# One attention batch and four places of an expert stage, rearranged among four engines

**Profile.** One profiled execution on the slowest core, in us unless ns is written; L12 is line 12 of the kernel. 1 busy time (PEld: TensorE's weight loads), 2 busy tenths in 40 slices (PEclk: granted clock), 3 DMA queues, 4 the chain that ended last, 5 costly groups with the idle time before them and its releaser, 6 DMA issues.

```text
span 317.2 us, 6111 instructions
## 1 busy us (share of the span) xinstructions
PE 274.9 (87%) x2509; PEld 131.6 (41%) x2509; DVE 183.1 (58%) x346; ACT 190.8 (60%) x222; POOL 140.3 (44%) x97
## 2 busy tenths in 40 slices
PE   1779999989776998978588989799999999999974
PEld 1744434256453564645455223235233523244323
DVE  3174687768765866748778647453771066262144
ACT  1032718298577778787485586684677467665710
POOL 1005221959995859854982222430533122230220
PEclk9999999999799999999789999999999999999999
DMA  7999971010001000000000000000100010001001
GB/s 172 278 348 350 213 112 38 0 36 2 0 3 34 3 0 2 2 3 2 0 2 2 1 2 0 2 0 11 24 1 0 2 33 2 0 1 35 0 2 33
DMA packets 18263, 13.90 MB, mean 44 GB/s; under 512 B 7836, under 2 KB 17438, under 8 KB 18236
## 3 DMA queue, kind: packets, MB, share of 16 engines
q1 hardware_dynamic: 13588, 9.06, 12.5%
q10 hardware_dynamic: 4648, 4.46, 5.0%
HBM read 11.68 MB, written 1.05 MB: 40 GB/s over the span
## 4 chain that ended last, share of the span: by engine, by line
PE 53%; POOL 14%; DVE 12%; issue 8%; ACT 5%; DMA 5%; SPq 2%; POOLq 0%; DVEq 0%
PE ps L1768 16%; POOL xs L1275 10%; PE ps L1748 7%; DMA xs<-x_dram 5%; PE ps L1750 4%; PE ps L1337 4%; PE ps L1531 3%; PE ps L1785 3%; PE ps L1778 2%; PE ps L1550 2%; DVE xs L1123 1%; PE ps L1367 1%; PE ps L1454 1%; POOL stats L1214 1%; PE ps L1504 1%
## 5 line engine op out<-in xcount | busy, mean ns | idle before, releaser
L1275 POOL TENSOR_TENSOR xs<-xs 128x1024 f16<-128x1024 f32 x32 | 69.6, 2193 | 17.0 <-ACT xs L632 14.3
L1307 POOL TENSOR_TENSOR xs<-xs 128x1024 f32<-128x1024 f32 x11 | 26.2, 2382 | 60.1 <-DVE xs L1123 60.1
L1123 DVE TENSOR_TENSOR xs<-ps,xs 128x512 f32<-128x512 f32 x30 | 19.3, 685 | 43.6 <-PE ps L1768 33.5
L694 ACT ACTIVATE xs<-ps,b_sb 128x1024 f32<-128x1024 f32 x32 | 33.9, 1110 | 15.9 <-PE ps L1751 15.9
L619 ACT ACTIVATE xs<-ps 128x1024 f16<-128x1024 f32 x32 | 32.9, 1027 | 10.1 <-PE ps L1531 10.0
L1748 PE MATMUL ps<-FA,WA 128*128 128x512 f16 x128 | 33.4, 381 | 4.3 <-ACT xs L632 1.5
L632 ACT ACTIVATE xs<-ps 128x1024 f32<-128x1024 f32 x32 | 32.9, 1027 | 5.7 <-POOL xs L1275 5.7
L931 DVE TENSOR_REDUCE mpart<-ps 128x1 f32<-128x512 f32 x48 | 31.4, 688 | 8.3 <-PE ps L1504 8.3
L1337 PE MATMUL ps<-xs,G 128*64 128x512 f32 (+1 forms) x160 | 31.4, 518 | 3.1 <-DMA xs<-x_dram 3.1
L1768 PE MATMUL ps<-xs,w_sb 128*64 128x512 f32 x128 | 30.8, 603 | 0.0
L694 ACT ACTIVATE QA<-ps,b_sb 128x1024 f32<-128x1024 f32 x16 | 17.0, 1111 | 14.8 <-PE ps L1751 14.6
(11 more groups left out here) (228 smaller groups left out, 556.2 us busy)
## 6 DMA issues: line engine op xcount, KB each, us to landing
xs<-x_dram ACTq DMA_DIRECT2D x3, 1024.0 KB, 17.4
xs<-x_dram SPq DMA_DIRECT2D x3, 1024.0 KB, 19.0
w1f<-w_dram SPq DMA_DIRECT2D x2, 512.0 KB, 16.1
out_dram<-h_tok SPq DMA_DIRECT2D x3, 256.0 KB
wf_sb<-wf_dram SPq DMA_DIRECT2D x1, 630.0 KB
xs<-x_dram SPq DMA_DIRECT2D x1, 576.0 KB, 8.9
xs<-x_dram ACTq DMA_DIRECT2D x1, 576.0 KB, 11.1
KA<-ktab_dram SPq DMA_DIRECT2D x4, 128.0 KB, 12.0
```

The lines of the kernel that those rows point to most:

```text
L694: nc.scalar.activation(hid(x), banks(2 * (x % 2), 2), ACT.Gelu, bias=b1_sb[:, n:n + 1], scale=1.0 / WSCALE).then_inc(gelu_done, 1)
L1123: nc.vector.tensor_tensor((eterm if p else esum)[:, part], ps[:, 4 + k, :], wspread[:, p % 2, part], ALU.mult).then_inc(term_ready, 1)
L1275: nc.gpsimd.tensor_tensor(Plo[:, t % PART_RING, :], P32[:, t % P_RING, :], Phi[:, t % PART_RING, :], ALU.subtract).then_inc(plo_done, 1)
L1307: nc.gpsimd.tensor_tensor(esum, esum, eterm, ALU.add).then_inc(sum_ready, 1)
```

**Timings so far.**

| what | before |
|---|---|
| median of 3 runs | 321.68 us (319.09 to 321.96) |
| the profiled execution | 318.98 us, span 317.2 us |
| busy: PE, ACT, DVE, POOL | 274.9, 190.8, 183.1, 140.3 us |
| shares of the chain that ended last: PE, POOL, DVE, issue, ACT, DMA | 53%, 14%, 12%, 8%, 5%, 5% |
| POOL low parts (L1275), 32 of 128x1024 | 69.6 us, 2193 ns each |
| low parts in that chain | 10% of the span |

**Computes.**

```python
h = concat([cls_tok, patches(x) @ W.T])                          # 4 x 1025 x 64
n = layernorm(h)
Q, K, V = n @ Wq.T + bq, n @ Wk.T + bk, n @ Wv.T + bv
h = h + softmax(Q @ K.T / 8 + bias) @ V                          # bias: cosines of |i - j|
n = layernorm(h)
w = softmax(top2(n @ Wg + bg))                                   # dense over 8 experts, 6 zeros
h = h + sum_e w[:, e] * (gelu(n @ W1[e] + b1[e]) @ W2[e] + b2[e])
```

**Change tried.** The low parts of the last batch from tile 3 on, and that of the last tile of the batch before, are made by DVE, with a semaphore of their own; POOL makes tiles 0, 1 and 2 and then the reciprocal root of the second norm. The values of the last batch are projected before the last tile of the batch before. The class rows are made among the first scores of the batch, the class sums in the first expert step behind `hidden(0, 1)`. In the expert stage, (1) `fold_sum` of the first three batches multiplies a float16 high and low part of `esum`, which DVE makes in the place of `eterm` (`split_sum`), by a float16 matrix; the last batch keeps float32. (2) The transposed weights of the second batch move from the last step of the first to the first step of the second. (3) Squares, variance and scaling of the third norm come a step later. (4) The class token's output is taken ahead of the third term of the last batch. Declarations of the new buffer and semaphores are left out, and indentation is cut by eight.

```diff
@@ -78,6 +78,7 @@
 eterm = later(own + 2 * AD + 2 * AE + SEQ, SEQ)
+esplit = eterm.bitcast(F16).rearrange("p (g n) -> p g n", g=2)
 ic = sb("ic", [128, 2 * 128])
@@ -339,15 +344,24 @@
           ((2, 3), (4, 5), (6, 7, 8), (9, 10), (11, 12, 13), (14, 15), (), ()))
-KEY_AT = (2, 2, 1, 1)
-CLASS_AT = (4, 4, 3, 3)
+KEY_AT = (2, 2, 1, 2)
+CLASS_AT = (4, 4, 3, 4)
 GATE_PARTS = [slice(TILES * q, TILES * q + TILES) for q in range(B)] + [slice(B * TILES, ALL)]
...
-LAST_SIDE = {2: "class rows", 4: "class scores", 6: "first norms"}
+LAST_SIDE = {4: "class scores", 6: "first norms"}
+LOW_ON_VECTOR = {(2, 7), (3, 3), (3, 4), (3, 5), (3, 6), (3, 7)}
+def low_of(b, t):
+    n = b * TILES + t + 1
+    by_vector = sum(divmod(k, TILES) in LOW_ON_VECTOR for k in range(n))
+    return (plo_vector, by_vector) if (b, t) in LOW_ON_VECTOR else (plo_done, n - by_vector)
@@ -623,12 +637,14 @@
                 project_queries_hi(B, batch_cols(B - 1), SEQ)
-            elif b == B - 1 and t == 0:
-                values_hi(B - 1)
+            elif b == B - 1 and t == 3:
+                square(N2, 128, TILES)
             elif b == B - 1 and t == TILES - 1:
...
-            act.wait_ge(plo_done, b * TILES + t + 1)
+            if b * TILES + t >= P_RING:
+                act.wait_ge(*low_of(*divmod(b * TILES + t - P_RING, TILES)))
             nc.scalar.activation(P32[:, t % P_RING, :], banks(2 * (t % 2), 2), ACT.Exp).then_inc(exp_done, 1)
@@ -641,8 +657,8 @@
                 class_key(b + 1)
-            if b == B - 1 and t == 2:
-                square(N2, 128, TILES)
+            if b == B - 2 and t == TILES - 1:
+                values_hi(B - 1)
             elif b == B - 1 and t == 5:
@@ -699,14 +715,15 @@
                 take_weights(0)
-                square(N2 + 2, 128, TILES)
             elif u == 3:
                 take_norm(1)
-            elif u == 7:
-                take_weights(1)
             if u in (2, 4, 6, 7):
                 copy_spread(0, min(u // 2 - 1, 2) if u < 7 else 3)
+            if u == 2:
+                square(N2 + 2, 128, TILES)
             return
+        if u == 0 and b == 1:
+            take_weights(1)
         if u == 0 and b < B - 1:
@@ -745,6 +762,7 @@
     nc.vector.tensor_tensor(fold[:, :], ic[:, 0:D], ic[:, D:2 * D], ALU.add).then_inc(ident16_set, 1)
+    nc.vector.tensor_tensor(fold16[:, :], ic[:, 0:D], ic[:, D:2 * D], ALU.add).then_inc(ident16_set, 1)
     for a in range(2):
@@ -918,7 +936,7 @@
     def class_key_rows(b):
-        dve.wait_ge(side_full[0], side(b, "key", 0))
+        dve.wait_ge(side_full[0], side(b, "key", 0) + (b == B - 1))
         if b:
@@ -954,7 +972,7 @@
-        dve.wait_ge(side_full[0], side(B - 1, "key", 0) + 1)
+        dve.wait_ge(side_full[0], side(B - 1, "row", 0) + 1)
         nc.vector.tensor_reduce(mcls[:, 0:2], ps[:, 6:8, :], AX_X, ALU.max).then_inc(rows_max, 1)
@@ -1030,6 +1048,18 @@
+    def low_part(b, t):
+        dve.wait_ge(exp_done, b * TILES + t + 1 + SCORE_RING)
+        dve.wait_ge(lo_used, b * TILES + t + 1)
+        nc.vector.tensor_tensor(Plo[:, t % PART_RING, :], P32[:, t % P_RING, :], Phi[:, t % PART_RING, :],
+                                ALU.subtract).then_inc(plo_vector, 1)
+    def low_parts(b, first, last):
+        for t in range(first, last):
+            if (b, t) in LOW_ON_VECTOR:
+                low_part(b, t)
@@ -1062,31 +1092,44 @@
         split_class_key(b + 1)
+        low_parts(b, TILES - 1, TILES)
...
     second_centre(0)
+    class_row_maxima()
     class_key_rows(B - 1)
-    class_row_maxima()
     norm_variance(N2, 128, TILES)
+    low_parts(B - 1, 3, 4)
     second_scale(0)
+    low_parts(B - 1, 4, 5)
     second_centre(1)
+    low_parts(B - 1, 5, 6)
...
     nc.vector.tensor_tensor(diagonal(Pzl), Pz32[:, :].rearrange("p (b t) -> p b t", b=B), diagonal(Pzh), ALU.subtract).then_inc(cq_split, 1)
+    low_parts(B - 1, 6, 7)
     norm_again(0)
+    low_parts(B - 1, 7, TILES)
     gate_ranks(0)
+    norm_variance(N2 + 1, 128, TILES)
+    normalise(B - 1)
...
     nc.vector.scalar_tensor_tensor(mine, ps[0:B, 7, 0:D], rcls[:, :], mine, ALU.mult, ALU.add).then_inc(cq_added, 1)
-    normalise(B - 1)
     gate_weights(0)
-    norm_variance(N2 + 1, 128, TILES)
     second_scale(1)
+    def split_sum(b):
+        dve.wait_ge(sum_ready, (b + 1) * (PAIRS - 1))
+        nc.vector.tensor_copy(esplit[:, 0, :], esum).then_inc(sum_hi, 1)
+        dve.wait_ge(sum_hi, b + 1)
+        nc.vector.tensor_tensor(esplit[:, 1, :], esum, esplit[:, 0, :], ALU.subtract).then_inc(sum_lo, 1)
@@ -1115,7 +1158,11 @@
         dve.wait_ge(pair_done, b * PAIRS + p + 1)
-        if p > 0 and not (b == 0 and p == 1):
+        if p == 0 and b:
+            dve.wait_ge(sum_lo, b)
+        elif p == 1 and b:
+            dve.wait_ge(fold_done, b)
+        elif p > 1:
@@ -1127,10 +1174,11 @@
                 second_centre(2)
-            elif u == 1:
+            elif u == 2:
                 norm_variance(N2 + 2, 128, TILES)
...
                 norm_again(1)
+            elif u == 4:
                 second_scale(2)
@@ -1156,8 +1204,6 @@
                 class_bias()
-            elif u == 7:
-                class_token()
@@ -1166,8 +1212,14 @@
                     add_tokens(b - 1)
+                if u == 6 and b == B - 1:
+                    class_token()
                 term(b, u // 2 - 1)
+            if u == 1 and b == B - 1:
+                split_sum(b - 1)
             beside(b, u)
+            if u == 1 and 0 < b < B - 1:
+                split_sum(b - 1)
@@ -1243,8 +1295,6 @@
-    pool.sem_inc(plo_done, P_RING)
@@ -1269,6 +1319,8 @@
         for t in range(first, last):
+            if (b, t) in LOW_ON_VECTOR:
+                continue
             pool.wait_ge(exp_done, b * TILES + t + 1 + SCORE_RING)
@@ -1294,9 +1346,9 @@
         low_parts(b, 0, TILES)
-    low_parts(B - 1, 0, 2)
+    low_parts(B - 1, 0, 3)
     rstd(N2, 128, TILES)
-    low_parts(B - 1, 2, TILES)
+    low_parts(B - 1, 3, TILES)
     gate_power(0)
@@ -1518,6 +1570,8 @@
         pe.wait_ge(ckey_lo, b + 1)
+        if b == B - 1:
+            pe.wait_ge(rows_max, 1)
         own(b, "key", 0)
@@ -1552,7 +1606,7 @@
     def values_low(b, t):
-        pe.wait_ge(plo_done, b * TILES + t + 1 + P_RING)
+        pe.wait_ge(*low_of(b, t))
         for i in range(TILES):
@@ -1591,6 +1645,8 @@
                     project_queries_keys(B, SEQ)
+                elif b == B - 1:
+                    class_rows()
                 scores(b, 3)
@@ -1625,14 +1681,12 @@
                 first_scores(b + 1)
+                if b == B - 2:
+                    project_values(B, TILES, 128)
         if more:
...
             transposed(B, TILES, 128)
-        elif b == B - 2:
-            project_values(B, TILES, 128)
-        elif b == B - 1:
-            class_sums()
         values_low(b, TILES - 1)
@@ -1661,7 +1715,7 @@
-        pe.wait_ge(side_free[0], side(B - 1, "key", 0))
+        pe.wait_ge(v_lo, B)
         pe.wait_ge(side_free[1], side(B - 1, "row", 1))
@@ -1708,9 +1762,7 @@
-        if what == "class rows":
-            class_rows()
-        elif what == "class scores":
+        if what == "class scores":
             pe.wait_ge(mcls_ready, B)
@@ -1782,14 +1834,20 @@
             to = ps[:, bank, D * i:D * i + D]
-            nc.tensor.matmul(to, esum[:, 128 * i:128 * i + 128], fold[:, :], start=True, stop=False)
+            if b < B - 1:
+                for g in range(2):
+                    nc.tensor.matmul(to, esplit[:, g, 128 * i:128 * i + 128], fold16[:, :], start=(g == 0), stop=False)
+            else:
+                nc.tensor.matmul(to, esum[:, 128 * i:128 * i + 128], fold[:, :], start=True, stop=False)
             nc.tensor.matmul(to, wT[:, cols(b, 128 * i, 128)], B2A[:, :], start=False, stop=False)
...
-        if u == 1:
+        if u == 0:
+            class_sums()
+        elif u == 1:
             pe.wait_ge(cq_added, 1)
@@ -1809,7 +1867,7 @@
             pe.wait_ge(spread_copied, 3)
-            transposed_weights(1)
+            spread_weights(0, 3)
@@ -1817,7 +1875,9 @@
         if u == 0:
-            if c < B:
+            if b == 1:
+                transposed_weights(1)
+            elif c < B:
                 transposed_norm(c)
@@ -1828,7 +1888,7 @@
         elif u == 2:
-            pe.wait_ge(sum_ready, b * (PAIRS - 1))
+            pe.wait_ge(sum_lo, b)
             fold_sum(b - 1)
@@ -1878,9 +1938,9 @@
                 beside_experts(b, u)
-            if b == 0 and u == 7:
+            if b == 1 and u == 0:
                 pe.wait_ge(wT_copied, 2)
-                spread_weights(0, 3)
+                transposed_norm(2)
```

More of the change, by code:

```diff
@@ L89, in build @@
         fold = sb("fold", [128, D])
+        fold16 = sb("fold16", [128, D], F16)
         wp_sb = sb("wp_sb", [128, 3 * D])
@@ L242, in build @@
         plo_done = sem("plo_done")
+        plo_vector = sem("plo_vector")
         hi_used = sem("hi_used")
@@ L289, in build @@
         sum_ready = sem("sum_ready")
```

(6 more changed lines are left out.)

**Predicted.** Low parts were taken to bound the last attention batch, PE the expert stage; 6 + 4.5 + 2.1 + 1.8 + 1 - 1 = 14.4 us, less 1 us for waits coming up behind, gave 308.3 us, 303.5 to 315.

**Effect.** New time over old: 0.9647, so faster.

| what | after |
|---|---|
| median of 4 runs | 309.29 us (308.18 to 310.71) |
| the kernel before, 4 runs | 320.85 us (319.09 to 321.96) |
| ratio, 95% interval | 0.9647 (0.9574 to 0.972), faster |
| the profiled execution | 310.39 us, span 308.6 us |

The medians differ by 11.6 us, the two profiled executions by 8.6 us: the one before (318.98 us) was faster than each of the four timed runs, and the one after was among the longer, with a mean granted TensorE clock of 0.972 where the two runs of 308.2 us had 0.989 and 0.994. The traces account for the 8.6 us; what the other 3 us are, no trace shows.

What follows compares the result with a forecast made beforehand.

Steps and rivals of the forecast that it cites:

- The ring of low parts: Last attention batch: POOL's low parts and root hold ACT; five low parts on DVE save about 6 us.
- A low part on VectorE: Last attention batch: a DVE subtraction of 1024 columns takes about 1.4 us, less than ACT's 2.1 us a tile.
- The rival: Last attention batch, expert folds: DVE slow beside POOL, only waits moved, about 323 us; 0.04 within 1%, 0.02 slower.
- The fold of the expert sum back into tokens: Expert stage: two float16 products instead of one float32 save 1.5 us a fold, 4.5 us in three.
- The transposed weights: Expert stage: moving the second batch's transposed weights takes away a wait of 2.1 us.
- The later squares of the third norm: Expert stage: squares taken later free ACT for gelu, a gain of 1 us.
- The later scaling of the third norm: Expert stage: scaling of the third norm a step later; the prediction's sum has no term for it.
- The class token: Expert stage, last batch: taking it earlier removes a wait of 2.2 us, of which 1.8 us is counted.
- The opening of the expert stage: Normalising and third variance ahead of the first gate weights, class sums no longer covering that wait: 1 us lost.
- The sum: Whole kernel: gains and loss add to 14.4 us; less 1 us for waits behind, 308.3 us.
- new waits: Whole kernel: 1 us taken off the gain for waits that come up behind.

**Why the prediction was right in the sum, and where steps of it missed.**

The change took the kernel from 320.85 to 309.29 us; 308.3 had been predicted, within 303.5 to 315. The main cause is the last attention batch, where the float32 exponentials wait in a ring of two for the low parts: from the copy of the last row of maxima to the last exponential it fell from 29.9 to 22.1 us, 3.7 us of it by making low parts on VectorE and 4.0 by the new order of small steps. With this part and the class sums alone the kernel took 312.98 us, 7.1 us below the 320.11 of before in the same comparison. The second cause is the float16 fold, 4.9 us in the timed comparison with float32 put back (314.21 us).

- **The ring of low parts, foreseen as 6 us; 7.7 came.** The place and the wait were right, the reason only in part. The prediction said that POOL's reciprocal root stopped the low parts and that moving five of them to VectorE was the cure. With all low parts back on POOL and everything else as changed, the kernel took 313.39 us and the stretch 25.9 us: over half of the gain stayed. POOL had not been held by the root's work (1.9 us) so much as by 4.23 us of idling for a sum of squares, which VectorE gave late; with only the root moved in the old kernel it still waited 0.79 and 1.12 us for PE's class key and class rows ahead of that sum, and with the new places it did not. Putting the root one tile later in the old kernel shortened the stretch by 1.0 us, the new places of class rows, class key, values and squares by 3.0 (not run singly), VectorE's low parts by 3.7.
- **A low part on VectorE, foreseen as 1.4 us; 1.22 us.** The 1.4 us were worked out from a subtraction of half the size. The rival, that VectorE would be as slow as its norm beside POOL (2.50 us for 512 columns), did not come, because with its low parts POOL's traffic left too: the same norm subtraction took 0.69 us. Once the two engines met: the low part of tile 3 took 1.88 us, and POOL's addition of 8 columns beside it 1.18 us where it takes 0.20 alone. The Trainium skill, "GPSIMD Engine Reference", section "Specifications", says that the two engines share SBUF interfaces and that VectorE instructions with two SBUF inputs contend for them; the traces agree.
- **The fold of the expert sum back into tokens, in float16 instead of float32, foreseen as 4.5 us; 4.5 in the trace, 4.9 timed.** A tile fell from 0.31 to 0.12 us, and PE never waited for VectorE's splitting.
- **The transposed weights, foreseen as a gain of 2.1 us; nothing.** This is the step that failed most. PE's wait of 2.1 us for the second batch's weights was read as the cost of transposing them in that place. But VectorE lists the whole gate chain of the second batch (the ranks of the experts, then their weights) ahead of the multiplication that makes the third term, and PE's outputs of step 6 need that term. With PE no longer asking for the weights, it waited the same 2.1 us for the term: the outputs of steps 4 and 6 were 10.0 us apart before, and 10.0 us with the weights moved and the scaling in its old step. In the new place PE waited 0.6 us for ACT's copy of the weights as well, and from step 6 to the first fold it took 14.1 us in that run, where it had taken 13.5.
- **The later squares of the third norm, foreseen as a gain of 1 us; nothing.** This step failed too. From the outputs of step 0 to those of step 2 the time did fall from 9.5 to 7.8 us, and PE's wait of 1.4 us for gelu went. But with the attention part alone, and the squares in their old step, it was 7.8 us as well. What had held gelu was VectorE's late centring ahead of the squares: ACT idled 2.63 us for it before and 1.28 us with the attention part alone, where VectorE normalises ahead of the first gate weights. Which of the attention part's moves did this was not run.
- **The later scaling of the third norm, which the sum left at nothing; a loss of 2.0 us.** VectorE's scaling came to stand between the second term and the gate chain and beside POOL's addition, where its cast took 2.49 us instead of 0.43. That lengthened PE's wait to 3.6 us, and PE's clock fell after it. With both repairs, scaling earlier and gate weights behind the term, the kernel took 303.78 us: 5.5 us of the changed kernel's time were this order and what followed from it (4.8 us by the ratios to the kernel before, as the two were timed apart).
- **The class token, foreseen as 1.8 us; 1.7.** Its wait of 2.2 us became 0.5 us for a term.
- **The opening of the expert stage, foreseen as a loss of 1 us; 1.7.** From the first hidden units to the first outputs it took 10.9 us before and 12.6 after. In a run whose clock stayed at its upper level there the same order took 11.3 us, so about 0.4 us are the order and the rest is the clock.
- **The sum.** 13.4 us of gain had been foreseen, with 1 us in it for new waits; 11.6 us came in the medians and 9.4 us in the two traces from the copy of the maxima on. From step 2 of the first expert batch to the first fold the traces show a loss of 4.2 us, where the moved weights were to bring 2.1: 2.0 us by the scaling, 1.6 by the lower clock after the long wait, 0.6 by the wait for ACT's copy. The attention batch, 1.7 us better than foreseen, made up a part of it. That the time came within 1 us of the forecast is in part luck: the traces from the copy of the maxima on show 4 us less than the 13.4 foreseen, and the medians lie 3 us further apart than the two profiled executions.

**What to carry to other kernels.**

When a wait of one engine is on the list, look at what its releaser does in order, up to the next thing that the waiting engine needs from it: a transfer of the demand to a later step gains nothing if the same queue is ahead of the next demand as well. Where an engine idles ahead of a small step and its main work stands behind, find out what makes that step's input late before moving the main work to another engine; here the order of small steps was worth as much (4.0 us) as six large subtractions moved to another engine (3.7 us). When a gap closes after several moves at once, put the move that was meant to close it back alone before giving it the credit: the later squares had none. And VectorE's subtractions and casts should be costed with POOL's work beside them and without it.

**What the runs showed of the hardware.**

The granted TensorE clock fell after the new wait. In the changed kernel PE idled 3.61 us and then ran the next outputs slower, in PE's timeline:

```profile
194.44 0.60 PE L1830 MATMUL ps<-w1f,sel_sb 128*128 128x512 f16 x2
198.66 3.03 PE L1820 MATMUL ps<-xs,w_sb 128*64 128x512 f32 x8 [3.61 <-DVE xs L1170]
201.62 1.59 PE L1800 MATMUL ps<-FA,WA 128*128 128x512 f16 x4
```

These eight take 1.94 us elsewhere in the same trace, the four of L1800 1.04. The mean granted clock, in windows of 10 us (busy us of PE, PEld, DVE, ACT and POOL with instructions, then the clock as a share of its upper level), is 0.97 and 0.86:

```profile
190.00:200.00 10.00, 5.96 (x28) 1.79 (x28) 6.80 (x19) 6.00 (x6) 2.46 (x2) 0.97 0.00 0
200.00:210.00 10.00, 9.38 (x50) 2.88 (x49) 2.93 (x3) 5.54 (x6) 3.88 (x2) 0.86 0.01 2
```

so for part of the second window it stood at its lower level, 1.2 of 2.4 GHz. From the outputs of step 6 to the first fold the changed kernel took 15.7 us, and with the scaling earlier or the term first 14.1: 1.6 us on top of the wait itself. After a wait of 3.6 us the same eight matmuls took 2.68 us in the run with all low parts on POOL and 3.68 us in the one with the float32 fold, so what the fall costs differs from trace to trace. A wait of 2.15 us in the run with the scaling earlier brought no such fall, but in the run of the attention part alone, with a wait of 2.1 us, the 15 us around it had a clock of 0.89. The Trainium skill, "TensorE: Matmul & The Clock Gate", section "HAM oscillation — how this bites in real kernels", describes such falls behind idle gaps of PE; the first case agrees, and the other two show that the length of the wait alone doesn't settle it.

Beside POOL, the length of a VectorE operation was not in proportion to its size. In the kernel with the gate weights behind the term, two VectorE operations of 64 columns, 0.23 us alone, started just after a POOL addition of 2.36 and 2.35 us: they took 1.75 and 2.35 us and ended within 0.1 us of it (188.30 against 188.21 us, 196.13 against 196.04). The cast of 2.49 us ended 0.3 us behind the POOL addition beside it. All three were over only when POOL's was.
